# GpSimd prepares the residual at a batch's beginning, two normalisations move by a step or two, and the first stacks are loaded in another order

**Trace summary.** One profiled execution on the slowest core, in us unless ns is written; L12 is line 12 of the kernel. 1 busy time (PEld: TensorE's weight loads), 2 busy tenths in 40 slices (PEclk: granted clock), 3 DMA queues, 4 the chain that ended last, 5 costly groups with the idle time before them and its releaser, 6 DMA issues.

```text
span 988.5 us, 24702 instructions
## 1 busy us (share of the span) xinstructions
PE 905.0 (92%) x8246; PEld 538.4 (54%) x8247; DVE 668.2 (68%) x1555; ACT 493.7 (50%) x961; POOL 423.3 (43%) x419
## 2 busy tenths in 40 slices
PE   7699999999989989899997689999999999999994
PEld 3122333333333333332332349988989999898994
DVE  4688898998988989879794345554555455445553
ACT  3087877877768768677786212222223222222221
POOL 5073443763736637546555432232323223222322
PEclk9599999999999999999999789999999999999998
DMA  6644272553825535418225233355353534353332
GB/s 161 214 133 149 82 247 72 168 182 98 266 70 173 198 103 177 154 51 288 57 86 227 96 110 43 48 128 129 53 128 44 129 51 109 66 127 49 46 50 32
DMA packets 95181, 118.51 MB, mean 120 GB/s; under 512 B 31060, under 2 KB 83828, under 8 KB 92052
## 3 DMA queue, kind: packets, MB, share of 16 engines
q0 software_dynamic: 20720, 68.07, 24.7%
q1 hardware_dynamic: 71312, 47.58, 18.0%
q10 hardware_dynamic: 3092, 2.15, 0.7%
HBM read 69.29 MB, written 48.17 MB: 119 GB/s over the span
## 4 chain that ended last, share of the span: by engine, by line
PE 65%; DVE 19%; DMA 8%; issue 3%; ACT 1%; POOL 1%; SPq 1%; POOLq 0%; DVEq 0%; ACTq 0%
PE PV L1373 16%; PE A L1360 15%; DVE mx L758 11%; PE PV L1219 9%; PE A L1194 7%; DMA meta_in<-rows_d 4%; PE M L1094 4%; PE Bp L1205 3%; DVE xn L750 2%; PE M L1103 2%; PE M L1138 2%; PE M L1122 1%; PE M L1348 1%; DVE stats L722 1%; PE M L1146 1%
## 5 line engine op out<-in xcount | busy, mean ns | idle before, releaser
L758 DVE TENSOR_REDUCE mx<-A 128x1 f32<-128x512 f32 x512 | 335.7, 679 | 65.3 <-PE A L1194 63.2
L645 ACT ACTIVATE pT<-Bp 128x512 f32<-128x512 f32 x512 | 287.7, 597 | 133.4 <-PE Bp L1205 131.6
L492 POOL DMA_INDIRECT out_rows<-pvs,meta_id x68 | 113.1, 1663 | 282.9 <-DVE pvs L1051 271.3
L710 ACT ACTIVATE xt<-A 128x512 f32<-128x512 f32 x136 | 81.3, 597 | 259.0 <-DVE xnT L1044 246.9
L1373 PE MATMUL PV<-whl,xnT 128*128 128x256 f16 x1632 | 189.4, 273 | 11.2 <-DVE xnT L1044 11.2
L1360 PE MATMUL A<-xT,whl 128*128 128x128 f16 x3264 | 193.4, 219 | 2.8 <-DVE xT L1034 2.0
L1360 PEld LDWEIGHTS A<-xT,whl 128*128 128x128 f16 x3264 | 187.2, 98 | 5.8 <-issue 3.2
L1194 PE MATMUL A<-kst,qst 48*128 48x512 f16 x512 | 168.3, 398 | 20.5 <-DVE mx L758 12.6
L1373 PEld LDWEIGHTS PV<-whl,xnT 128*128 128x128 f16 x1632 | 156.5, 98 | 29.6 <-DVE xnT L1044 12.5
L1205 PE MATMUL Bp<-qst,kst 50*128 50x512 f16 x512 | 164.8, 388 | 6.0 <-ACT pT L645 4.9
L1194 PEld LDWEIGHTS A<-kst,qst 48*128 48x128 f16 x512 | 34.4, 94 | 210.1 <-DVE mx L758 132.6
(11 more groups left out here) (155 smaller groups left out, 867.0 us busy)
## 6 DMA issues: line engine op xcount, KB each, us to landing
wst<-in_w POOLq DMA_DIRECT2D x16, 1024.0 KB, 8.9
wsp<-wsh POOLq DMA_DIRECT2D x16, 1024.0 KB, 6.2
whl<-wsp POOLq DMA_DIRECT2D x8, 2048.0 KB, 9.4
xrow<-rows_d SPq DMA_DIRECT2D x71, 128.0 KB, 2.2
ct<-in_ctxT SPq DMA_DIRECT2D x8, 512.0 KB, 4.7
scr_k<-parts SPq DMA_DIRECT2D x32, 128.0 KB
kst<-scr_k SPq DMA_DIRECT2D x64, 64.0 KB, 2.0
scr_q<-parts SPq DMA_DIRECT2D x32, 128.0 KB
```

Source lines behind the costliest of these rows:

```text
L492: pool.indirect_dma_start(out, bass.IndirectOffsetOnAxis(meta_id[:, 0:1], axis=0), ys, None, compute_op=ALU.add).then_inc(S["scat"], 16)
L645: nc.scalar.activation(pT[:, s % 2, HEADS[j], :], Bp[:, j % 2, :], ACT.Exp, scale=DH ** -0.5 / UP ** 2).then_inc(S["exp"], 1)
L710: nc.scalar.activation(hf[:, T * k:T * k + T], A[:, k, :], ACT.Gelu, scale=1.0 / WSC).then_inc(S["gelu"], 1)
L758: v.tensor_reduce(mx[:, S_ // 4 % 2, head, qt:qt + 1], A[:, bank["a", k], :], AX.X, ALU.max).then_inc(S["red"], 1)
```

**Old kernel.**

| what | value |
|---|---|
| median of 3 runs (lowest to highest) | 993.85 us (993.29 to 999.48) |
| the profiled execution's own time | 990.14 us |
| its span in the profile | 988.5 us |
| TensorE matmul busy in the span | 905.0 us (92%) |
| VectorE busy | 668.2 us (68%) |
| ScalarE busy | 493.7 us (50%) |
| GpSimd busy | 423.3 us (43%) |
| mean granted TensorE clock | 0.969 |
| first score matmul starts | 32.62 us |
| attention of the batches ends, tail begins | about 545 us |

**Task.**

```python
def reference(x, ctx, wq, wk, wv, wo, router_w, w1, w2):   # and biases bq, bk, bv, bo
    h = _layernorm(x)                                       # x, ctx: 8 x 512 x 256, f32
    q = (h @ wq.T + bq).reshape(8, 512, 16, 16)             # 16 heads of 16
    k, v = ctx @ wk.T + bk, ctx @ wv.T + bv                 # reshaped alike
    scores = jnp.einsum('bthd,bshd->bhts', q, k) / 4.0
    attn = jnp.einsum('bhts,bshd->bthd', jax.nn.softmax(scores), v)
    x = x + attn.reshape(8, 512, 256) @ wo.T + bo
    f = _layernorm(x).reshape(-1, 256)
    topv, topi = jax.lax.top_k(jax.nn.softmax(f @ router_w.T), 2)   # 2 of 8 experts
    cw = weights of the two, normalised, on their experts
    y = gelu(f @ w1[e]) @ w2[e]                             # hidden 1024, for each expert e
    return x + sum over e of cw[:, e] * y
```

**Patch.**

- The bias loads of Q and K have a semaphore of their own (`cin_b`); TensorE's first wait is for the weights `wk` alone, and GpSimd's scaling of the biases waits for the biases.
- In batch 0 the four projections are computed, split and stored in the order 2, 0, 3, 1 (first half of K, first half of Q, second halves) instead of 2, 3, 0, 1, and both halves of the first stack are loaded before the second halves are stored.
- GpSimd's `residual` of batch t is no longer computed in batch t itself, between the splits of projections 3 and 1, but in batch t + 1, after the split of projection 0; that of the last batch comes after two loads of expert weights.
- GpSimd's first two loads of expert weights wait until VectorE has reduced the first score tile.
- The four VectorE operations that normalise xn stand at (12, 3), (13, 0), (13, 1), (13, 3) of step and tile instead of (12, 2), (12, 3), (13, 0), (13, 1).

```diff
--- before.py
+++ after.py
@@ -35,7 +35,7 @@
 W_CW, W_ID, ROWW = XW, XW + E, XW + E + 1
 WSC = 256.0
 PARTS = 2
-ORDER = ((2, 3, 0, 1),) + ((0, 2, 3, 1),) * (B - 1)
+ORDER = ((2, 0, 3, 1),) + ((0, 2, 3, 1),) * (B - 1)
 KS, KM = 48, 50
 UP, TOP = 4.0, 1024.0
 HEADS = (2, 0, 3, 1)
@@ -157,7 +157,7 @@
         M = [A[:, RING - 1, :], M1[:], M2[:]]
         bank, freed = ring_plan()
 
-        names = """cin cin_k cin_q x_in xr_in ct_in bn ag lnv_s y0 nw xn_s xnT_ps xnT_sb qk_ps raw hi lo
+        names = """cin cin_k cin_b cin_q x_in xr_in ct_in bn ag lnv_s y0 nw xn_s xnT_ps xnT_sb qk_ps raw hi lo
             v_ps v_sb bvc bo_ps bo_s a_done red b_done exp pv pve pvt rec_s attn_g attnT_ps attnT_sb o_ps x1_s xb
             x1_st bn2 ag2 lnv2 y02 nw2 xn2_s xh xl xn2T_ps xn2T_sb lgT_ps lgT_sb lg_ps rtc ex cw_s rank_ps
             slot idw sct maxT neg fin warm_src ones_s kst_top top_src rw_zero tabs padd w_s w_h w_l wprep xrow_in xrow_s t_ps xT_s
@@ -238,7 +238,7 @@
             load_ct(0)
             for i, bias in enumerate((bk, bq)):
                 sp.dma_start(bqk[:, 2 - 2 * i:4 - 2 * i], bias.rearrange("(h p) -> p h", p=P),
-                             allow_slow_non_contiguous=True).then_inc(S["cin_k"], 16)
+                             allow_slow_non_contiguous=True).then_inc(S["cin_b"], 16)
             load_w(wv, wvT, S["cin"])
             sp.dma_start(bvT[:], bv.rearrange("(c p) -> p c", p=P), allow_slow_non_contiguous=True).then_inc(S["cin"], 16)
             sp.dma_start(bob[:], bo.rearrange("(a n) -> a n", a=1).to_broadcast([P, D])).then_inc(S["cin"], 16)
@@ -248,9 +248,9 @@
             for i in ORDER[0][:2]:
                 store_parts(0, i)
             load_stack(0, 0, True, (1,))
-            store_parts(0, ORDER[0][2])
             load_stack(0, 0, True, (0,))
-            store_parts(0, ORDER[0][3])
+            for i in ORDER[0][2:]:
+                store_parts(0, i)
             load_ct(1)
             for g in range(1, 4):
                 load_stack(0, g, True)
@@ -353,7 +353,7 @@
             once(nc.gpsimd.affine_select(out=tie[:], in_=tie[:], compare_op=ALU.is_ge, fill=TINY, base=-1,
                                          pattern=[[1, E], [-1, E]], channel_multiplier=0), 14)
 
-            wait(pool, S["cin_k"], 16 * 3)
+            wait(pool, S["cin_b"], 16 * 2)
             once(nc.gpsimd.tensor_scalar(bqk[:], bqk[:], UP, None, ALU.mult), 15)
 
             pool.dma_start(out[N:N + P], pad_row[:, 0:D]).then_inc(S["scat"], 16)
@@ -437,6 +437,7 @@
             wait(pool, S["cin"], 16 * 5)
             for c in range(KC):
                 nc.gpsimd.tensor_scalar(bvc[:, c], ones[:], bvT[:, c:c + 1], None, ALU.mult).then_inc(S["bvc"], 1)
+            wait(pool, S["red"], 1)
             for k in range(2):
                 prep(0, k)
 
@@ -445,6 +446,8 @@
                 expert_low(b, 0, (0,))
                 if not last:
                     split(n, 0, False)
+                if not first:
+                    residual(t)
                 expert_low(b, 0, (1, 2))
                 if not last:
                     split(n, 2, False)
@@ -456,8 +459,6 @@
                     rows(t, first=(b == 1))
                 if not last:
                     split(n, 3, False)
-                residual(b)
-                if not last:
                     split(n, 1, False)
 
             batch(0, True, False)
@@ -470,6 +471,7 @@
 
             load_weights(0, 0)
             load_weights(1, 1)
+            residual(B - 1)
             scatter(B - 2)
             rows(B - 1, False)
             scatter(B - 1)
@@ -662,8 +664,8 @@
                 xnT_copy(0, c, True)
             act.wait_ge(S["xn_s"], TT)
             act.dma_start(xt[:], x[1:2].rearrange("a (t p) d -> p (a t) d", p=P)).then_inc(S["x_in"], 16)
-            part1(0, 3, True, 0)
-            part1(0, 0, True, 2)
+            part1(0, 0, True, 0)
+            part1(0, 3, True, 2)
             part1(0, 1, True, 0)
             v_copy(0, 0, True, 2)
             rstd(1, 0)
@@ -884,8 +886,8 @@
                     if (s, j) == (8, 2):
                         newton(m, 0, 2)
                         newton(m, 0, 3)
-                    if (s, j) in ((12, 2), (12, 3), (13, 0), (13, 1)):
-                        tt = ((12, 2), (12, 3), (13, 0), (13, 1)).index((s, j))
+                    if (s, j) in ((12, 3), (13, 0), (13, 1), (13, 3)):
+                        tt = ((12, 3), (13, 0), (13, 1), (13, 3)).index((s, j))
                         normalise(xn, xt, m, 0, (S["xnT_ps"], 2 * m), (tt,))
 
                 def behind(s, j):
@@ -1072,7 +1074,7 @@
 
             pe.wait_ge(S["warm_src"], 1)
             keep_busy(WARM_START, PV[:], pT[:, 0, 0, 0:T // 2].bitcast(BF16))
-            pe.wait_ge(S["cin_k"], 16 * 3)
+            pe.wait_ge(S["cin_k"], 16)
 
             def xnT_piece(n, c, after):
 
@@ -1293,11 +1295,11 @@
             pe.wait_ge(S["ponce"], 6)
             for c in range(KC):
                 xnT_piece(0, c, (S["xn_s"], TT) if c == 0 else (S["xnT_sb"], 1))
-            for c in range(KC):
-                qk_half(0, 3, c, None, 0)
             pe.wait_ge(S["cin_q"], 16)
             for c in range(KC):
-                qk_half(0, 0, c, (S["raw"], 1), 2)
+                qk_half(0, 0, c, None, 0)
+            for c in range(KC):
+                qk_half(0, 3, c, (S["raw"], 1), 2)
             for c in range(KC):
                 qk_half(0, 1, c, (S["raw"], 2), 0)
             pe.wait_ge(S["cin"], 16 * 5)
```

**After the run.** New time over old: 0.9886, so faster.

The kernel with the change takes 981.49 us (median of four runs, 979.02 to 986.69), the kernel before 993.57 us (median of four, 992.0 to 999.48). The ratio of the times is 0.9886 with a 95% interval of 0.9846 to 0.9926, so the change makes the kernel 0.7 to 1.5% faster. The profiled execution after took 981.67 us with a span of 980.1 us; before it was 990.14 and 988.5 us.

A forecast was written before the change was run, and what follows sets the result against it. It took the limits to be the start's wait for the first stack and TensorE's waits for score banks in steps 12 to 15. Gains of 4 + 7 - 2 = 9 us gave 985 us, range 979 to 991.

The forecast's parts named there:

- That VectorE waits for GpSimd: In the batches, VectorE's normalisation takes 1.85 us beside GpSimd's residual and ends 0.14 us after it, so it is waiting.
- The gain in the batches: Batches 2 to 5: without the hold, 1.5 to 2 us of 3.6 us can come back in each, about 7 us.
- taking 1.7 us of the difference between batch 4 and batch 1: Of the 3.6 us between batches 4 and 1, routing work is 1.7 us of TensorE's busy time at most.
- The charge at the new place: At its new place the residual meets few short VectorE operations: 0.3 us lost in each of six batches, 2 us.
- The largest fear: At batch beginnings the residual delays VectorE and later splits; TensorE idles and loses clock, 2 us in seven batches: 1004 us.
- The start: Before the first score: about 4 us gained, from Q's earlier split 1.8, its store about 1, its load 1.
- the biases' own semaphore: At the start: gives 0 to 1 us, counted 0, since context data must land and scaled biases are still needed.
- the stack's load: At the start: the load of 7.30 us shortens by 1 us when the expert weights stay out of its way.
- The normalisation's later slots: In the batches: no gain counted for them; the split remaining beside the normalisation still delays one operation.

**Why the prediction was right, and which of its terms were not.**

The forecast was 985 us, with 979 to 991 us as the range; 981.49 us was measured, 12.1 us below the kernel before where 9 us had been worked out: 4 from the start, 7 from the batches, less 2 for the residual at its new place. The greater chance, 0.57, had been given to a change within 1%; the measured 1.1% (0.7 to 1.5) lies just on the other side.

**The main cause.** GpSimd's addition of the bias to the residual, 2.4 us in one operation, held VectorE's normalisation, which took 1.85 us instead of 0.40. VectorE then freed the score banks (the PSUM banks in which score tiles wait to be reduced) too late: in batch 3 TensorE waited 1.61 us for one, and its granted clock then fell to 0.50 for some 3 us. With the residual alone moved to the next batch's beginning, where VectorE has almost nothing that it can hold, that wait and that fall are gone. The five parts of the batches where the normalisation runs went from 95.69 to 84.05 us in sum, and the kernel became 0.64% faster (0.22 to 1.06%). With the residual left in its batch but put behind the last of GpSimd's splits of the projections instead of before it, the split came as early and the time was 996.9 us against 993.85: it is the meeting of the two operations that costs, not the order of the splits.

The early start is the second cause, 4.7 us at the first copy of a finished PV tile. That copy lies at 64.94 to 67.56 us in the four kernels with the old start and at 58.67 to 60.20 us in the four with the new one. What is left of it at the end is less sure: with the parts of the start alone the kernel took 987.54 us against 993.85, but its ratio, 0.9971, has an interval (0.9933 to 1.0008) that takes in no change.

**That VectorE waits for GpSimd.** The forecast read it from one pair of rows, where the normalisation ended 0.14 us after the residual. It was right: over all eight kernels, 89 of the 90 normalisations behind the start that take more than 0.45 us end 0.14 to 0.16 us after a GpSimd operation. The Trainium skill's page "SBUF — State Buffer", section "Who interferes with whom", says that the two engines share a pair of ports as an exclusive lock, that a tensor_scalar can take it in a fast mode that uses two ports, and then whoever issues second is fully blocked, and that an operation with two inputs in SBUF contends with GpSimd's reads. The traces agree: the normalisation, a tensor_scalar from SBUF, waits (0.40 us free, 1.85 us held), the score reductions from PSUM stay at 0.68 us beside the residual, and a small tensor_tensor with two SBUF inputs waits too (0.86 us beside the residual, 0.36 us before the change). They don't say in which mode the normalisation runs.

**The gain in the batches.** The forecast allowed 1.5 to 2 us in each of batches 2 to 5, 7 us. It was sized too low: in the profile the parts with the normalisation gained 8.9 us in batches 2 to 5 (1.83, 1.32, 3.05, 2.73), and with the residual's move alone 11.0 us (1.58, 3.27, 3.31, 2.82). The step that failed is taking 1.7 us of the difference between batch 4 and batch 1, all that TensorE was busier, for routing work that would stay. It was nearly all the clock: after the change, with both batches at 1.00, TensorE is busy for 59.19 us in batch 4 and 58.97 us in batch 1, a difference of 0.2 us. The same 117 matmuls of batch 4's last quarter took 17.41 us at a granted clock of 0.91 before and 15.64 us at 1.00 after. Batch 3 kept its clock of 0.91 with the change (17.25 us busy) and gained only 1.32 us.

**The charge at the new place.** The forecast charged 0.3 us in six batches, 2 us. The mechanism was right and the sum too: the operation that writes the row of routing weights took 0.86 instead of 0.36 us, and four batches lost 0.50 us each; with 0.2 and 0.1 us in two more it is 2.3 us. The largest fear, that the splits behind it would be late and the clock would fall there, did not come.

**The start.** The forecast counted 4 us: 1.8 because the first half of Q is split one projection earlier, 1 because its store no longer queues, 1 because its load is faster. The first score came 7.1 us earlier, and 4.7 us of that was left at the first PV copy. Three steps were off.

First, the biases' own semaphore was counted as nothing. But TensorE's first projection started at 7.47 instead of 9.38 us and ScalarE's first copy with the bias at 9.57 instead of 11.46, and the transposes behind them came 1.2 us earlier.

Second, the stack's load was to shorten by 1 us because the weights stay out of its way. TensorE's whole wait for it, 5.98 us before, was gone, and not for the hold on the weights: with the hold taken away the first score stayed at 25.56 us. The order did it, since the first half of Q is split, stored and loaded before the weights start. So a gain of this kind came, but for another reason and larger.

Third, the forecast did not look at what would eat the gain. The load of the row maxima, hidden before, became a wait of 1.13 us, and more of the first batch now runs at the low clock. The engines around the first Bp matmul, before and then after (columns: stretch, us, busy time of PE, PEld, DVE, ACT, POOL, granted clock, DMA share, GB/s):

```profile
44.00:50.00 6.00, 5.78 (x14) 1.25 (x14) 6.00 (x12) 1.53 (x3) 0.00 (x0) 0.50 0.32 118
50.00:56.00 6.00, 6.00 (x24) 1.34 (x24) 3.83 (x7) 4.72 (x10) 3.58 (x5) 0.75 0.00 1
```

```profile
38.00:44.00 6.00, 4.53 (x13) 0.77 (x12) 4.87 (x9) 1.15 (x3) 0.00 (x0) 0.50 0.62 193
44.00:50.00 6.00, 6.00 (x21) 1.05 (x19) 2.55 (x4) 3.61 (x7) 3.23 (x4) 0.51 0.00 0
50.00:56.00 6.00, 6.00 (x35) 1.41 (x33) 5.62 (x12) 5.15 (x10) 3.78 (x5) 1.00 0.16 45
```

Read in slices of 1 us, the clock is at half (1.2 GHz) until 49.5 us after and until 53 us before, and full (2.4 GHz) from there. Batch 0 (its first Bp matmul) begins at 42.2 us after and at 47.8 us before, so 7.3 us of it instead of 5.2 us are at half clock. By an estimate from these figures that costs 1 us, about what the gain loses from the first Bp matmul (5.61 us) to the first PV copy (4.74 us). That the 4.7 us come near the 4 us of the forecast is therefore partly luck: it counted too little for the first score and nothing for what is lost behind it.

**The normalisation's later slots.** The forecast gave them no gain of their own, and the runs agree: alone they made the five parts of the batches 3.9 us longer in sum and the kernel 996.07 us against 993.85; taken back from the whole change, the kernel had 0.9835 of the time before, against 0.9886 with them, intervals that overlap.

**What stays open.** How the 7.1 us of the first score divide between semaphore and order was read from the traces and not run; nor was the hold on the weights run with the old order, where their traffic may have lengthened the stack's load. In the sum of the profile, 10.7 us were gained at the end of the last batch and 8.4 us at the end of the program; the experts gave back 2 us in untouched code, and the medians show 12.1 us. Over the eight kernels the experts' share goes from 402.7 to 408.8 us, so no term below 2 us was judged by the times alone. The forecast's 9 us lie between the 8.4 us of the profile and the 12.1 us of the medians, and that is partly luck too, for the start came out 0.7 us and the batches 1.9 us above their terms. The last quarter of batch 7 took 0.9 us longer after than before; with the residual's move alone it did not, and why isn't shown.

**What to carry to other kernels.**

When an elementwise operation of VectorE on SBUF sometimes takes several times its usual duration, compare its end with the ends of GpSimd's operations: if it always ends about 0.15 us after one of them, it was waiting, and the cure is to move GpSimd's longest operation to where VectorE reads PSUM. Price such a hold by the stretch around it, because a short stall of TensorE can cost as much again in clock. A gain at a kernel's start should be followed to the first steady batch before it is counted, for the loads and the clock behind it take their part.

**What was not expected of the hardware.**

- In batch 3, VectorE was busy 1.4 us longer when the residual held one of its operations (16.60 against 15.17 us), and that part of the batch took 2.9 us more: 1.45 us of it were the same matmuls at a granted clock of 0.91 instead of 1.00, the rest was idle.
- Whether the clock falls hangs on little: the last quarter of batch 2 took 17.20 us at 1.00 in the kernel after and 19.03 us at 0.91 in the one with the weights not held, and batch 3 took 18.71 us at 0.91 and 17.00 us at 1.00 in the same two. In the kernel after, TensorE had the same two waits, of 0.74 and 0.63 us, in batch 3, where the clock fell to 0.50 behind them, and in batch 4, whose last quarter stayed at 1.00.
- A stack load mostly took 1.8 to 2.0 us, but up to 7.9 us in the first 36 us of the kernels, beside loads of weights and context, and once 10.02 us by the chain of waits, beside loads and stores of 1 MB.
